# Adding D times x to a scan's output on TensorE instead of VectorE, and making the scan's last multiply by C on VectorE

## The chip, the cores and the metric

The kernel runs as one program on the 8 cores of one Trainium2 chip, one launch. Each core takes half of one of four sequences of 512 tokens; the cores that hold a second half also compute the first half as a prefix. There are no exchanges between cores. The metric is the device time of the slowest core in microseconds (us), here and in all that follows. PE is TensorE (PEld its weight loads), DVE is VectorE, ACT is ScalarE, POOL is GpSimd and SP is SyncE.

## What is computed

The block is a Mamba layer, a mixture-of-experts layer, a second state-space layer and the same mixture-of-experts layer again. The change lies in the Mamba layer, whose core is this (H = 256 channels, 16 states):

```python
xc = _silu(xc)                                   # after the convolution
dBC = xc @ x_proj_w.T
delta = _softplus(delta @ dt_proj_w.T + dt_proj_b)
deltaA = jnp.exp(delta[..., None] * A)
BX = (delta * xc)[..., None] * Bm[:, :, None, :]
_, hs = jax.lax.associative_scan(_scan_combine, (deltaA, BX), axis=1)
y = jnp.einsum('blhn,bln->blh', hs, Cm) + D * xc
out = y * _silu(z) @ out_proj_w.T
return x + out
```

What follows it, the mixture of experts, needs `x + out` normalised before its router and its experts can run.

## The kernel before

`phase_mamba_ffn` handles 512 tokens in two halves of 256, h = 0 and h = 1. Channels lie on the 128 partitions, twice (KD = 2), so that a tile of one half is 128 partitions by 2 x 256 elements, 512 in all. Each half has 16 scan steps, one for each state n; over both halves they are numbered 0 to 31. A step is a relay of all engines:

- ACT makes the decays, two exponentials (`decays`, L1196), some steps ahead.
- PE spreads a row of B over the partitions (`broadcast_B`, L1018) into one of three banks; it is asked for two steps ahead.
- DVE multiplies that bank by u (`inject`, L1340) and runs two scans along the 256 tokens (`scan`, L1351), which write a slot of a ring of four in SBUF, `hs`.
- POOL multiplies the slot by a row of C that a DMA has spread over the partitions (`read_out`, L911), into a slot of `hc`; in half 0 it first keeps the last column (L907).
- PE adds the slot of `hc` to the PSUM bank `yps` with an identity matrix as weights (`accumulate`, L1028).

When half h is summed up, DVE adds D times x in two instructions (`skip`, L1362), one for each 128 channels, out of `yps` into the SBUF tile `y2`, and multiplies `y2` by silu(z) into `g` (`gate`, L1369). PE multiplies `g` by the output weights (`out_proj`, L1044) and DVE adds the result to the residual (`add_output`, L1377), takes its statistics (L558 to L565), POOL the root (L422), and DVE normalises (L570).

Each engine runs its instructions strictly in the order in which the code issues them, and between engines only semaphores hold. The order is written out by hand: in tables keyed by step (`pieces`, `between`, `after_scan` on DVE, `front_pieces` and `ffn_pieces` on PE), other work is laid between the steps. `between` runs between the two scans of a step, `after_scan` behind the second. So `skip(0)` stands after step 18 (n = 2 of half 1) and `gate(0)` inside step 19; PE's `accumulate(16)`, which overwrites `yps`, waits for `skip(0)`; `out_proj(0)` stands on PE behind `accumulate(17)`, and `add_output(0)` on DVE behind step 20 and the inject of step 21.

At the end of the scan DVE runs `weigh(1)` (L626, L632, the gates of the second tile), four of six instructions of `combine(0)` (L653, L656, the weighted sum of the experts), `skip(1)`, `gate(1)`, the other two, and `add_output(1)`. PE runs `accumulate(30)`, `accumulate(31)`, `experts(0, 3)` (L479, L482), `out_proj(1)`, `experts(1, 0)`, `mix(0)` (L489, L496), `experts(1, 1)`, `turn_z(2)` and so on. POOL runs the last `read_out`, `diagonals(1)` (L429), then 13 memsets (L1524) for constants of the next layer, and `scales` (L422).

## Time and profile before

| what | us |
|---|---|
| median of three runs | 249.85 |
| lowest and highest | 249.27, 250.04 |
| the profiled execution's own time | 252.14 |
| its span, on the slowest core (3) | 249.5 |
| spans of the eight cores | 245.6 to 249.5 |

| engine, core 3 | busy us | share of the span |
|---|---|---|
| PE | 203.8 | 82% |
| DVE | 181.8 | 73% |
| ACT | 118.2 | 47% |
| POOL | 94.6 | 38% |

The span counts from the first to the last instruction of a core; the 2.6 us between it and the execution's own time lie around it. Shares over the whole span say little here, since the layers have different bounds: the scan steps fill roughly 35 to 117 us, the first two of the four tiles of experts follow up to 152 us, and the second state-space layer and the last experts take the rest. In rows of an engine's timeline the columns are start, duration (both us), engine, line, operation, output<-input with shapes, and a count xN of instructions merged in one row; in brackets stand the idle time before it and whom it waited for. Two rows can overlap by some hundredths, as the next instruction starts while the one before drains.

### The profile page before, as it was taken

Reading aid. Unit: us, or ns where it says so; the run is one execution under the profiler, and the core shown is the slowest. Engines: PE = TensorE matmul, PEld = TensorE weight load, DVE = VectorE, ACT = ScalarE, POOL = GpSimd, SP = SyncE. Lnnn points to the kernel's source line nnn. Section 1 sums busy time; section 2 is a strip of 40 time slices with the busy share of each in tenths; the row PEclk is TensorE's granted clock in tenths of the full one; section 3 lists DMA queues with packets and bytes.
Section 4 is the critical chain, followed back from the end, with each engine's and each line's share of the span. In section 5 each row is a group of like instructions: output and inputs, shape, how many; then the busy total and the mean of one; then the engine's idle time right before and its main releaser. Section 6 shows DMA issues by size and latency. Waiting matters only on the chain. (4 is left out here: it accounts for less than half of the span.)

```text
span 249.5 us, 3613 instructions; the slowest of 8 cores (245.6 to 249.5 us)
## 1 busy us (share of the span) xinstructions
PE 203.8 (82%) x1214; PEld 132.8 (53%) x1214; DVE 181.8 (73%) x430; ACT 118.2 (47%) x221; POOL 94.6 (38%) x137
## 2 busy tenths in 40 slices
PE   7469989864776778796899997794998999998981
PEld 6258676321211343432466554652787999974641
DVE  1256499999999989999769797649857648266542
ACT  7203699993676224441157432475671125033340
POOL 7033007755445426547964112217088300102011
PEclk9958999999557587999999999999599999999997
DMA  4869474420202020200000000000010100000000
GB/s 106 240 147 287 144 222 119 128 88 0 84 0 84 3 84 1 84 0 0 0 3 0 1 0 4 0 0 0 8 26 22 25 13 3 3 0 0 0 21 22
DMA packets 11420, 12.30 MB, mean 49 GB/s; under 512 B 3718, under 2 KB 9866, under 8 KB 11402
## 3 DMA queue, kind: packets, MB, share of 16 engines
q1 hardware_dynamic: 11402, 12.08, 16.2%
q8 instruction: 9, 0.15, 0.2%
q14 instruction: 9, 0.07, 0.1%
HBM read 11.25 MB, written 0.29 MB: 46 GB/s over the span
## 5 line engine op out<-in xcount | busy, mean ns | idle before, releaser
L911 POOL TENSOR_TENSOR shared_region<-shared_region,m_c_sb 128x512 f32<-128x512 f32 x32 | 40.5, 1266 | 20.1 <-DVE shared_region L1351 19.9
L1028 PE MATMUL m_yps<-shared_region,ident 128*128 128x512 f32 x64 | 40.9, 729 | 6.1 <-DVE m_y L1362 3.7
L1196 ACT ACTIVATE shared_region<-m_delta,m_a_neg 128x256 f32<-128x256 f32 x64 | 27.5, 496 | 14.0 <-DVE shared_region L1351 11.5
L1028 PEld LDWEIGHTS m_yps<-shared_region,ident 128*128 128x128 f32 x64 | 14.5, 231 | 11.4 <-issue 5.0
L656 DVE SCALAR_TENSOR_TENSOR f_acc<-f_s,f_gate,f_acc 128x256 f32<-128x256 f32 x30 | 14.7, 491 | 3.3 <-ACT f_s L532 2.1
L1018 PE MATMUL m_Bps<-m_bc,m_sel 96*128 96x512 bf16 x22 | 9.5, 438 | 8.9 <-DVE shared_region L1351 8.9
L1351 DVE TENSOR_TENSOR_SCAN shared_region<-shared_region,m_carry,m_Bps 128x256 f32<-128x256 f32 x22 | 15.9, 740 | 0.9
L907 POOL COPY m_carry<-shared_region 128x2 f32<-128x2 f32 x16 | 3.0, 185 | 31.7 <-DVE shared_region L1351 31.7
L1340 DVE TENSOR_TENSOR m_Bps<-m_u,m_Bps 128x512 f32<-128x512 f32 x22 | 14.9, 677 | 0.0
L1351 DVE TENSOR_TENSOR_SCAN shared_region<-shared_region,m_Bps 128x256 f32<-128x256 f32 x22 | 14.1, 674 | 0.8
L479 PE MATMUL m_front<-f_parts,f_zh 128*128 128x512 f16 x48 | 14.3, 379 | 0.4 <-ACT f_s L532 0.4
L1018 PEld LDWEIGHTS m_Bps<-m_bc,m_sel 96*128 96x128 bf16 x22 | 2.3, 104 | 21.8 <-DVE shared_region L1351 20.9
L532 ACT ACTIVATE f_s<-m_front,scale_back 128x512 f32<-128x512 f32 x12 | 8.1, 682 | 11.0 <-PE m_front L482 11.0
L978 PE MATMUL m_front<-m_xc,m_w_conv 128*128 128x256 f32 x32 | 10.3, 492 | 3.3 <-DMA m_conv_b<-in_L_attn_a_conv_b 3.3
L2443 DVE SCALAR_TENSOR_TENSOR s_st<-s_st,s_ecs,s_sps 128x64 f32<-128x64 f32 x32 | 6.5, 274 | 7.7 <-PE s_sps L2011 7.7
L83 ACT ACT_TABLE_LOAD x9 | 11.5, 1283 | 0.2
L1795 POOL TENSOR_TENSOR s_rr<-s_ms,shared_region 128x1 f32<-128x1 f32 x2 | 1.1, 546 | 27.6 <-DVE s_ms L2462 27.6
L978 PEld LDWEIGHTS m_front<-m_xc,m_w_conv 128*128 128x128 f32 x32 | 8.0, 255 | 5.3 <-issue 3.6
L1995 PE MATMUL s_yps<-s_e,shared_region 128*32 128x32 f32 x256 | 10.3, 225 | 0.0
L1995 PEld LDWEIGHTS s_yps<-s_e,shared_region 128*32 128x32 f32 x256 | 9.7, 151 | 0.6 <-issue 0.3
L2210 ACT ACTIVATE s_e<-s_dps 128x512 f32<-128x512 f32 x8 | 4.8, 595 | 9.8 <-PE s_dps L1973 9.8
L479 PE MATMUL m_front<-f_parts,f_zl 128*128 128x512 f16 x24 | 9.1, 379 | 0.0
(400 smaller groups left out, 512.6 us busy)
## 6 DMA issues: line engine op xcount, KB each, us to landing
m_c_sb<-m_c_rows SPq DMA_DIRECT2D x8, 512.0 KB, 3.8
split_whole<-in_L_ffn_expert_w SPq DMA_DIRECT2D x8, 256.0 KB, 8.0
s_w_in<-in_L_attn_b_W_in SPq DMA_DIRECT2D x2, 656.0 KB, 7.0
m_w_conv<-in_L_attn_a_conv_w SPq DMA_DIRECT2D x1, 1024.0 KB, 9.6
x_res<-in_L_attn_a_x SPq DMA_DIRECT2D x2, 256.0 KB, 7.2
m_w_in<-in_L_attn_a_in_proj_w SPq DMA_DIRECT2D x1, 512.0 KB, 6.7
s_w_out<-in_L_attn_b_W_out SPq DMA_DIRECT2D x1, 512.0 KB, 9.7
shared_region<-s_y SPq DMA_DIRECT2D x32, 16.0 KB, 1.8
```

The costliest lines, as they stand in the source:

```text
L83: self.nc.scalar.activation(self.out[:, self.n:self.n + 1], self.one[:], func)
L479: nc.tensor.matmul(hps, z_part[:, q, k, :], self.weights.parts[:, j, w_part, k, :], start=(k == 0 and z_part is self.zh and w_part == 0), ...
L532: nc.scalar.activation(self.s[:, q, EB * j:EB * (j + 1), :].rearrange("p e n -> p (e n)"), self.h_bank(unit), ACT.Silu, scale=self.scale.b ...
L656: ins = nc.vector.scalar_tensor_tensor(acc, self.s[:, q, e, :], gate, acc, ALU.mult, ALU.add)
L911: nc.gpsimd.tensor_tensor(hc[:, step % NHC], hs[:, step % NHS], bc_mid(c_sb[:, quad % 2, n % NCQ, :], KD), ALU.mult).then_inc(s_hc, 1)
L978: mm = nc.tensor.matmul(bank_of(h, CV)[:, m * TH:(m + 1) * TH], w_conv[:, j, k, m * P:(m + 1) * P], xc[:, k, h * TH + j:h * TH + j + TH], ...
L1018: nc.tensor.matmul(bx[step % len(bx)], sel[:, n, :], bc_mid(bc3[:, h, :], KD), start=True, stop=True).then_inc(s_B, 1)
L1028: nc.tensor.matmul(yps[:].rearrange("p k t -> p (k t)"), ident[:], hc[:, step % NHC].rearrange("p k t -> p (k t)"), start=(n == 0), stop=( ...
L1196: ins = nc.scalar.activation(dA[:, step % NDA, m, :], delta[:, h, m, :], ACT.Exp, scale=a_neg[:, m, n:n + 1])
L1340: nc.vector.tensor_tensor(bank, u[:, h], bank, ALU.mult).then_inc(s_bx, 1)
L1351: ins = nc.vector.tensor_tensor_scan(hs[:, step % NHS, m, :], dA[:, step % NDA, m, :], bx[step % len(bx)][:, m, :], carry[:, n, m:m + 1] i ...
L1995: mm = nc.tensor.matmul(yps[i * Q:(i + 1) * Q, j, c * Q:(c + 1) * Q], xbd[:, m, c].rearrange("p i q g -> p (i q) g")[:, :, NG * j + i], e[ ...
```

## The change

1. `skip(h)` is taken out of DVE. In its place PE adds D times x into `yps` by two matmuls of 128x256 each for each half, whose weights are diagonal matrices of D and whose moving operand is `xs`: `accumulate_skip(0)` behind step 10 of half 0, `accumulate_skip(1)` behind step 5 of half 1 (behind `accumulate(19)`).
2. POOL makes the diagonals once, in front of `ffn.constants`, one product of 128x256, in a buffer that is free until later.
3. `gate(h)` multiplies `yps` out of PSUM by silu(z). `gate(0)` moves from inside step 19 to where `skip(0)` was. `accumulate(16)` waits for `gate(0)`.
4. The product with C of step 31 moves from POOL to DVE (`read_out_last`), directly behind the scan. POOL's `diagonals(1)` follows its product of step 30.
5. `gate(1)` stands behind two, not four, instructions of `combine(0)`.

```diff
+        skip_diag = ffn.diag[:, 1]
...
+            def skip_diagonals():
+
+                pool.wait_ge(s_wa, 32)
+                nc.gpsimd.tensor_tensor(skip_diag, bc_mid(ident[:], KD), bc_last(d_skip[:], P), ALU.mult).then_inc(s_dd, 1)
+
...
             residual(1)
+            skip_diagonals()
             ffn.constants(pool)
...
-            for n in range(NS):
+            for n in range(NS - 1):
                 read_out(1, n)
...
                 if n == 0:
 
-                    pe.wait_ge(*(s_y2, 1) if h else (s_sz, 1))
+                    pe.wait_ge(*(s_g, 1) if h else (s_sz, 1))
...
+            def accumulate_skip(h):
+
+                pe.wait_ge(s_xs, KD * (h + 1))
+                pe.wait_ge(s_dd, 1)
+                for k in range(KD):
+                    nc.tensor.matmul(yps[:, k, :], skip_diag[:, k, :], xs[:, h, k, :], start=False, stop=False,
+                                     skip_group_check=True)
...
-                            6: lambda: x_proj(1), 8: lambda: dt_proj(1)}
+                            6: lambda: x_proj(1), 8: lambda: dt_proj(1), 10: lambda: accumulate_skip(0)}
...
-            ffn_pieces = {3: lambda: out_proj(0), 7: lambda: turn_z(0),
+            ffn_pieces = {3: lambda: out_proj(0), 5: lambda: accumulate_skip(1), 7: lambda: turn_z(0),
...
-            def skip(h):
-
+            def gate(h):
                 dve.wait_ge(s_hcu, NS * (h + 1))
-                for m in range(KD):
-                    ins = nc.vector.scalar_tensor_tensor(y2[:, m, :], xs[:, h, m, :], d_skip[:, m:m + 1],
-                                                         yps[:, m, :], ALU.mult, ALU.add)
-                ins.then_inc(s_y2, 1)
-
-            def gate(h):
-                dve.wait_ge(s_y2, h + 1)
                 dve.wait_ge(s_sz, h + 1)
-                nc.vector.tensor_tensor(g[:], y2[:], sz[:, h], ALU.mult).then_inc(s_g, 1)
+                nc.vector.tensor_tensor(g[:], yps[:], sz[:, h], ALU.mult).then_inc(s_g, 1)
+
+            def read_out_last():
+
+                step, quad = 2 * NS - 1, 2 * NS // NCQ - 1
+                dve.wait_ge(s_scan, step + 1)
+                dve.wait_ge(s_cs[quad % 2], 16 * (quad // 2 + 1))
+                dve.wait_ge(s_hcu, step - NHC + 1)
+                dve.wait_ge(s_hc, step)
+                nc.vector.tensor_tensor(hc[:, step % NHC], hs[:, step % NHS],
+                                        bc_mid(c_sb[:, quad % 2, NCQ - 1, :], KD), ALU.mult).then_inc(s_hc, 1)
...
-            after_scan = {2: lambda: skip(0), 9: lambda: ffn.take_logits(dve, 0), 10: lambda: ffn.find_ties(dve),
+            after_scan = {2: lambda: gate(0), 9: lambda: ffn.take_logits(dve, 0), 10: lambda: ffn.find_ties(dve),
...
-            between = {2: lambda: split.low(dve, 2), 3: lambda: gate(0), 4: lambda: split.low(dve, 3),
+            between = {2: lambda: split.low(dve, 2), 4: lambda: split.low(dve, 3),
...
+            read_out_last()
             ffn.weigh(dve, 1)
-            ffn.combine(dve, 0, stop=4)
-            skip(1)
+            ffn.combine(dve, 0, stop=2)
             gate(1)
-            ffn.combine(dve, 0, start=4)
+            ffn.combine(dve, 0, start=2)
             add_output(1)
```

## Rows read from the trace of the kernel before

**Rows 1.** The cores' spans and mean granted clock: the two slowest.

```profile
core 3: 249.5 us, clock 0.910
...
core 6: 249.0 us, clock 0.903
```

**Rows 2.** Timeline of DVE, core 3, around the end of half 0's output.

```profile
81.88 0.84 DVE L1362 SCALAR_TENSOR_TENSOR m_y<-m_xs,m_d_skip,m_yps 128x256 f32<-128x256 f32 x2
...
89.77 0.69 DVE L1377 TENSOR_TENSOR x_res<-x_res,m_front 128x512 f32<-128x512 f32 x1 [0.51 <-PE m_front L1044]
```

**Rows 3.** Timeline of DVE, core 3, behind the last scan.

```profile
117.11 1.27 DVE L632 SCALAR_TENSOR_TENSOR f_gate<-f_rank,f_wt 128x8 f32<-128x8 f32 x1
...
118.67 1.83 DVE L656 SCALAR_TENSOR_TENSOR f_acc<-f_s,f_gate,f_acc 128x256 f32<-128x256 f32 x3
120.43 0.86 DVE L1362 SCALAR_TENSOR_TENSOR m_y<-m_xs,m_d_skip,m_yps 128x256 f32<-128x256 f32 x2
121.33 0.69 DVE L1369 TENSOR_TENSOR m_g<-m_y,m_sz 128x512 f32<-128x512 f32 x1
121.94 1.00 DVE L656 SCALAR_TENSOR_TENSOR f_acc<-f_s,f_gate,f_acc 128x256 f32<-128x256 f32 x2
124.17 0.69 DVE L1377 TENSOR_TENSOR x_res<-x_res,m_Bps 128x512 f32<-128x512 f32 x1 [1.24 <-PE m_Bps L1044]
```

**Rows 4.** Timeline of PE, core 3, behind the last scan.

```profile
118.41 1.13 PE L1028 MATMUL m_yps<-shared_region,ident 128*128 128x512 f32 x2 [1.15 <-POOL shared_region L911]
119.37 0.59 PE L479 MATMUL m_front<-f_parts,f_zh 128*128 128x512 f16 x2
...
122.07 1.99 PE L1044 MATMUL m_Bps<-m_w_out,m_g 128*128 128x256 f32 x8 [1.03 <-DVE m_g L1369]
```

**Rows 5.** Busy time by stretch, core 3: stretch, its length; PE, PEld, DVE, ACT, POOL; granted clock, DMA.

```profile
84.00:86.00 2.00, 2.00 (x5) 0.69 (x4) 1.99 (x4) 0.56 (x2) 0.52 (x1) 0.50 0.03 8
126.00:152.00 26.00, 24.86 (x139) 14.54 (x137) 20.76 (x57) 14.30 (x29) 9.06 (x21) 1.00 0.00 1
175.00:222.00 47.00, 45.97 (x558) 41.30 (x558) 28.41 (x81) 17.98 (x33) 13.92 (x11) 0.94 0.05 13
```

**Rows 6.** Timeline of PE, core 3, around the end of half 0's output.

```profile
82.87 2.05 PE L1028 MATMUL m_yps<-shared_region,ident 128*128 128x512 f32 x2 [3.72 <-DVE m_y L1362]
...
86.84 2.82 PE L1044 MATMUL m_front<-m_w_out,m_g 128*128 128x256 f32 x8
```

**Rows 7.** Timeline of PE, core 3: a pair of 128x256 matmuls, and the two places.

```profile
39.88 1.02 PE L978 MATMUL m_turn_bank<-m_xc,m_w_conv 128*128 128x256 f32 x4
...
61.98 0.61 PE L1018 MATMUL m_mix_bank<-m_bc,m_sel 96*128 96x512 bf16 x1 [0.70 <-DVE shared_region L1351]
...
93.18 0.39 PE L1018 MATMUL m_Bps<-m_bc,m_sel 96*128 96x512 bf16 x1 [1.37 <-DVE shared_region L1351]
```

**Rows 8.** Timeline of POOL, core 3, behind the last scan.

```profile
117.09 1.26 POOL L911 TENSOR_TENSOR shared_region<-shared_region,m_c_sb 128x512 f32<-128x512 f32 x1 [1.01 <-DVE shared_region L1351]
118.45 0.65 POOL L429 TENSOR_TENSOR f_diag<-ident,f_gate 128x256 f32<-128x256 f32 x1
119.66 5.32 POOL L1524 MEMSET shared_region<- 128x8 f32 x13 [0.55 <-PE m_yps L1028]
126.22 0.70 POOL L422 TENSOR_TENSOR f_rstd<-f_ve,f_half 128x2 f32<-128x2 f32 x1 [1.25 <-DVE f_ve L565]
```

**Rows 9.** Timeline of DVE, core 3, ahead of the scan.

```profile
22.02 1.52 DVE L235 SCALAR_TENSOR_TENSOR s_w_in_parts<-s_w_in 128x1312 f16<-128x1312 f32 x1 [0.79 <-DMA s_w_in<-in_L_attn_b_W_in]
```

**Rows 10.** One line's instructions, core 3: shortest/median/longest in ns, first and last start.

```profile
L632 DVE SCALAR_TENSOR_TENSOR f_gate<-f_rank,f_wt x6: 167/167/1266, 113.9 to 234.0; 128x8 f32<-128x8 f32 x6
```

**Rows 11.** Busy time by stretch, core 0, columns as for core 3.

```profile
118.00:120.00 2.00, 2.00 (x6) 0.67 (x5) 1.93 (x6) 0.00 (x0) 1.76 (x12) 0.50 0.00 0
```

**Rows 12.** Timeline of PE, core 0, behind the last scan.

```profile
116.45 1.66 PE L1028 MATMUL m_yps<-shared_region,ident 128*128 128x512 f32 x2 [1.15 <-POOL shared_region L911]
...
120.61 1.89 PE L1044 MATMUL m_Bps<-m_w_out,m_g 128*128 128x256 f32 x8
```

More of the change, by code:

```diff
@@ L795, in phase_mamba_ffn @@
         s_hcu = sem("hc_used")
-        s_y2 = sem("y2_ready")
+        s_dd = sem("skip_diagonals_ready")
         s_g = sem("g_ready")
```

## The prediction, made before the changed kernel was built or run

> **What bounds the kernel now.** I read the spans of the cores first: core 3 is the slowest at 249.5 us, core 6 follows at 249.0 [rows 1], so all that follows is worked out on core 3. The timelines of the engines came next, around the two places that the change touches. Through the scan steps DVE runs without a gap; it has one, 0.51 us, in front of `add_output(0)`, where it waits for `out_proj(0)` on PE [rows 2]. Behind the last scan DVE has a second gap, 1.24 us, in front of `add_output(1)` [rows 3], and there PE itself has stood still for 1.03 us because `g` came late from DVE [rows 4]. Last I read the busy time by stretch: from 126 to 152 us PE is busy 24.86 of 26 us and from 175 to 222 us 45.97 of 47 [rows 5]. From `out_proj(1)` on PE sets the pace, and DVE, ACT and POOL wait upon it or follow at fixed distances. So the change is worth what it moves the start of `out_proj(1)` on PE, 122.07 us before [rows 4]. All that is won ahead of it must come through there.
>
> **Half 0: `skip(0)` goes, and little comes of it.** The two instructions of `skip(0)` take 0.84 us as a row and DVE is free for the next some 0.76 us after their start at 81.88 [rows 2]. `gate(0)` reads PSUM instead of SBUF. No row of before has this product from this bank; the nearest is `add_output`, which also takes one 128x512 operand from PSUM and one from SBUF, at 0.69 us, and the gate out of SBUF takes 0.69 too [rows 3]. I take 0.69, with no gain or loss for the gate itself; the ends are 0.59 and 0.79, a tenth on each side, since both neighbours agree. DVE therefore comes to `add_output(0)` 0.76 us earlier, at 88.5. But PE is what it waits for there. `accumulate(16)` starts at 82.87, 0.15 us behind the end of `skip(0)` at 82.72 [rows 2, 6]. In the changed kernel it waits for `gate(0)`, which ends at 81.88 + 0.69 = 82.57, so it starts at 82.72: 0.15 us earlier. Behind it are queued a spread of B, `accumulate(17)` and `out_proj(0)`, which starts at 86.84 and lasts 2.82 us, all at the half clock, granted 0.50 there [rows 5, 6]. This queue keeps its length, so DVE restarts 0.15 us earlier, not 0.76; its wait grows from 0.51 to about 1.1 us. The gain carried on is 0.15 us.
>
> **The matmuls that take over the skip.** Two 128x256 matmuls of this kind appear as four instructions in 1.02 us, of which PE is held 0.87 [rows 7]; at the half clock that is about 1.7. The first pair lies behind step 10, in front of a spread of B that had waited 0.70 us for the scan, the second in front of one that had waited 1.37 [rows 7]. The second hides whole. The first sticks out by 0.2 at full clock and by 1.0 at half, but the spread it delays is asked for a step ahead, so some 2 us of scan lie behind it and DVE doesn't see it. I take nothing for both; if that cover were gone the first would cost up to 1.0. `accumulate_skip` waits for `xs` and the diagonals, both made tens of microseconds before. The diagonals cost POOL what `diagonals` costs, 0.65 us [rows 8], ahead of the scan, where DVE is soon to stand 0.79 us for a DMA anyway [rows 9]; `ffn.constants` is queued behind it and needed only by the routing. Nothing, at most 0.65.
>
> **The end of the scan, step by step.** This is where the gain lies.
> - The last product with C. On POOL it starts at 117.09 and lasts 1.26 us [rows 8], and `accumulate(31)` starts at 118.41 [rows 4]. On DVE it has two SBUF operands of 128x512, as the old gate, 0.69 us [rows 3]. It starts at about the same 117.08, so it ends at 117.77, 0.58 before POOL did; with the hand-over to PE at 0.06 us as before, `accumulate(31)` starts at about 117.83, and with the 0.15 us from half 0 at 117.68. That is 0.73 us earlier. POOL's product of step 30 is over a microsecond before, so its wait costs nothing.
> - `weigh(1)` behind it. L632 takes 1.27 us for a 128x8 tile and ends just as POOL's product does [rows 3, 8]. With no product on POOL it should cost 0.17, as at least half of its six occurrences do [rows 10]. I take 1.1 saved, against 0.69 us that the new product adds to DVE.
> - `combine(0)`, two of its six, and `gate(1)`. From 117.6: `weigh` to 117.9, the first product 0.35, the second 0.5 (two take 1.00 [rows 3]), up to 0.35 more beside POOL's `diagonals(1)`, since three took 1.83 beside it [rows 3, 8]. That is 118.8 to 119.1. `gate(1)` also waits for `accumulate(31)`, whose record lasts 1.13 us [rows 4], to 118.81 and some 0.1 of semaphore. So the gate runs from about 119.0 to 119.7.
> - PE. `experts(0, 3)` starts 0.96 us behind `accumulate(31)` and ends, by the gap of 1.03 in front of 122.07, at 121.04 [rows 4]; that is 2.63 us from the start of `accumulate(31)`. From 117.68 it ends at 120.31 by its last record; its slot is free somewhat sooner, about 120.15, as the next one overlaps the tail. `g` is there at 119.7. So `out_proj(1)` starts at 120.15 instead of 122.07: **1.92 us** earlier, 0.15 from half 0, 0.58 from the product, 1.03 from the stall and 0.16 from the overlap with the matmul before it.
>
> What is late next? DVE has four instructions of `combine(0)` behind the gate, 2.0 us, to 121.7; `out_proj(1)` ends about 122.1, so DVE still waits, and `mix(0)` on PE isn't due before 123.5. On POOL the 13 memsets wait for `accumulate(31)`, so they move by 0.73 only: from 119.66 to 118.93, and end at 124.25 [rows 8]. The root L422 is due 1.92 earlier, at 124.30. They fit with 0.05 us to spare: of the 1.25 us that POOL stood there [rows 8] nearly all is used. A further gain at `out_proj(1)` would be eaten there until other slack gives.
>
> The Trainium skill bears on this sum at one point (page "SBUF — State Buffer", section "SBUF: two separate sides"): DVE and GpSimd share a port pair under an exclusive lock, and a DVE instruction with two SBUF inputs is blocked whole by a GpSimd instruction that reads SBUF. L632 at 1.27 us, ending with POOL's product, agrees [rows 3, 8]. By that rule the gate out of PSUM can't be blocked, and the new product could be if a POOL product were still running; none is. If the rule didn't hold here, L632 would stay at 1.27, the gate would end near 120.8 and the gain would be 1.3 instead of 1.92.
>
> **The sum.** The profiled execution took 252.14 us, so 252.14 - 1.92 = 250.2. The median of the runs shown is 249.85, 2.3 below the profiled one, and I carry the same difference to it: 249.85 - 1.92 = **247.9 us**.
>
> **The rivals.**
> - *Low clock takes the gain back.* On core 0 the same stretch ran at a granted 0.50 [rows 11]: `accumulate(31)` took 1.66 us and `out_proj(1)` started 4.16 us behind it, with no wait for `g` [rows 12]. On core 3 that was 3.66 us with the stall [rows 4]. If the half clock strikes core 3 or 6 in the changed kernel, `out_proj(1)` starts at 117.68 + 4.16 = 121.84, a gain of 0.2: 249.6. For it: five of the eight cores have it before, of which core 0 stands here for all. Against it: PE idles less in front, since its gap of 1.15 us [rows 4] shrinks to about 0.4. Chance 0.13. The Trainium skill (page "TensorE: Matmul & The Clock Gate", Part 1) has activity release the clock and idleness bring the half rate back; [rows 11, 12] agree.
> - *Slower.* The same mechanism going on: the low stretch begins at `accumulate(31)` and also covers `out_proj(1)` and what follows. Each microsecond of it costs half of one on a PE that sets the pace. With 1.92 us in hand it loses from 3.8 us of low clock on; the stretch around `out_proj(0)` lasted from 82.87 to about 88.5, 5.6 us [rows 5, 6], and would cost 2.8: 249.85 + 0.9 = 250.7. Chance 0.07.
> - *A wait in place of the stall.* `gate(1)` is late (L632 stays blocked, `diagonals(1)` blocks `combine`), or POOL's memsets hold the root up: part of the 1.03 stays and the gain is 0.9 to 1.4, 248.5 to 249.0. Chance 0.15. For it: 0.05 us of slack on POOL. Against: 0.45 on the gate, and 0.9 us of PE work in front of `turn_z(2)`.
> - *More than the sum.* Fewer idle gaps keep the clock up in stretches where PE sets the pace (it is 0.94 from 175 to 222 us [rows 5], 47 x 0.06 = 2.8 us below full), or cores like core 0 lose their low stretch: gain 2.4 to 3.5, 246.4 to 247.4. Chance 0.12.
> - *The diagonal matmuls don't hide*, so that the skip is only moved from one engine to another: the first pair delays B as above, up to 1.0, 248.9 from my forecast. Chance 0.03.
>
> **How the numbers follow.** The forecast has 0.50. The range must leave out no more than 2 in 10: from the low end of "more" to the price of the low clock, 246.4 to 249.7, which leaves out the slower case and part of the others' edges. This kernel's runs can tell about 0.3%, 0.75 us, from no change. Faster than 249.1: forecast 0.50, more 0.12, wait 0.15, B 0.03, together 0.80. Within 0.3%: the low clock, 0.13. Slower by over 0.3%: 0.07; it ends at 250.7, just past the bound of 250.6.
>
> **What would show each step.** L1362 gone, and DVE's wait at `add_output(0)` grown to 1.1 us with `add_output(0)` itself only 0.15 earlier against its step. L632 at 0.2 us, the new product at 0.69, the gate at 0.69. `accumulate(31)` 0.7 us behind the last scan's end instead of 1.4, no wait of `out_proj(1)` for `g`, and 2.5 us between the two. POOL's wait in front of L422 near zero. From there on everything at the old distances. It would be wrong if the granted clock in 116 to 122 us of the slowest core is 0.5, if the gate shows a wait on PE longer than 0.3 us, or if the distance from `out_proj(1)` to the end changes by more than half a microsecond.

## The result: 246.88 us, and the profile of the changed kernel

The changed kernel takes 246.88 us (246.82 to 247.18) beside 249.94 (249.27 to 250.58) for the kernel before, run on the same chip: a ratio of 0.987, 95% interval 0.9837 to 0.9902. The forecast was 247.9, so 1.0 us more was gained than the sum held. Lines below 900 kept their numbers; the gate is now L1377, the last product with C on DVE is L1386, and `accumulate`, `out_proj`, `add_output`, the scan and POOL's read-out are L1036, L1060, L1395, L1367 and L913. (In the expectations VectorE, TensorE and GpSimd are the DVE, PE and POOL of the profile.) The time lies in the stated range, but nearer to the middle of the band that the prediction gave to "more than the sum" (246.4 to 247.4) than to the forecast.

The cores' spans, columns as in [rows 1]: the one that is now slowest, and core 3, on which the prediction was worked out.

```profile
core 3: 242.4 us, clock 0.940
...
core 5: 245.1 us, clock 0.927
```

Timeline of DVE on core 5, around the end of half 0 and behind the last scan ([rows 2, 3] before):

```profile
80.17 0.67 DVE L1377 TENSOR_TENSOR m_g<-m_yps,m_sz 128x512 f32<-128x512 f32 x1
...
87.69 0.69 DVE L1395 TENSOR_TENSOR x_res<-x_res,m_front 128x512 f32<-128x512 f32 x1 [0.93 <-PE m_front L1060]
...
114.97 0.69 DVE L1386 TENSOR_TENSOR shared_region<-shared_region,m_c_sb 128x512 f32<-128x512 f32 x1
...
115.78 0.17 DVE L632 SCALAR_TENSOR_TENSOR f_gate<-f_rank,f_wt 128x8 f32<-128x8 f32 x1
...
116.25 0.71 DVE L656 SCALAR_TENSOR_TENSOR f_acc<-f_s,f_gate,f_acc 128x256 f32<-128x256 f32 x1
116.89 0.68 DVE L1377 TENSOR_TENSOR m_g<-m_yps,m_sz 128x512 f32<-128x512 f32 x1
117.49 2.11 DVE L656 SCALAR_TENSOR_TENSOR f_acc<-f_s,f_gate,f_acc 128x256 f32<-128x256 f32 x4
120.19 0.69 DVE L1395 TENSOR_TENSOR x_res<-x_res,m_Bps 128x512 f32<-128x512 f32 x1 [0.60 <-PE m_Bps L1060]
```

Timeline of PE on core 5, the same two places ([rows 6, 4] before):

```profile
80.98 2.05 PE L1036 MATMUL m_yps<-shared_region,ident 128*128 128x512 f32 x2 [3.54 <-DVE m_g L1377]
...
84.95 2.64 PE L1060 MATMUL m_front<-m_w_out,m_g 128*128 128x256 f32 x8
...
115.72 1.13 PE L1036 MATMUL m_yps<-shared_region,ident 128*128 128x512 f32 x2 [0.54 <-DVE shared_region L1386]
116.68 0.59 PE L479 MATMUL m_front<-f_parts,f_zh 128*128 128x512 f16 x2
...
118.19 1.89 PE L1060 MATMUL m_Bps<-m_w_out,m_g 128*128 128x256 f32 x8
```

Timeline of POOL on core 5 ([rows 8] before):

```profile
116.03 0.66 POOL L429 TENSOR_TENSOR f_diag<-ident,f_gate 128x256 f32<-128x256 f32 x1 [2.02 <-DVE f_gate L632]
116.97 5.33 POOL L1542 MEMSET shared_region<- 128x8 f32 x13 [0.28 <-PE m_yps L1036]
122.40 0.70 POOL L422 TENSOR_TENSOR f_rstd<-f_ve,f_half 128x2 f32<-128x2 f32 x1
```

All that the prediction drew for this place is there. L632 takes 0.17 us and not 1.27. The gate out of PSUM takes 0.67 to 0.68. `out_proj(1)` starts with no wait for `g`, 118.19 - 115.72 = 2.47 us behind `accumulate(31)` (3.66 in [rows 4], 4.16 in [rows 12]). The root L422 starts with no idle time in front of it.

One core's times are shifted by when its loads land, so I measure by stages. This table is worked out from the timelines of all eight cores, as their mean in us: from the first scan to `add_output(0)`, on to `accumulate(31)`, on to `out_proj(1)`, on to the end of the core's span, and the sum. "Low" counts the cores with over 4 us in the third stage. The experiments stand in it too. The stages come from one profiled execution of each kernel, the time is a median of several; for e4 the profiled execution, at 246.47, was the fastest of nine. The experiments ran on other chips, where the kernel before took 250.11 (e1 to e4), 250.22 (e5 to e8), 250.85 (e9 to e11) and 250.53 us (e12), so times are compared by their ratio to it. The medians leave out executions in which the cores of one die ran slower at a lower granted clock (two of six of e7, at 254.7 and 261.8, one of twelve of e2, and one of the kernel before).

| kernel | to add_output(0) | to accumulate(31) | to out_proj(1) (low) | to end | sum | median time |
|---|---|---|---|---|---|---|
| before | 53.85 | 28.63 | 3.97 (5) | 127.10 | 213.56 | 249.94 |
| after | 53.70 | 28.02 | 2.47 (0) | 126.50 | 210.69 | 246.88 |
| e1_read_out_only | 53.81 | 28.02 | 2.82 (0) | 126.29 | 210.95 | 247.9 |
| e2_pool_last | 53.68 | 28.63 | 3.32 (4) | 126.42 | 212.06 | 248.93 |
| e3_four_parts | 53.68 | 28.02 | 3.02 (0) | 126.71 | 211.43 | 247.52 |
| e4_three_more | 53.80 | 28.02 | 2.47 (0) | 126.44 | 210.72 | 248.03 |
| e5_one_more | 53.62 | 28.40 | 2.69 (1) | 127.16 | 211.86 | 248.38 |
| e6_add_later | 54.93 | 26.66 | 2.48 (0) | 126.70 | 210.76 | 247.59 |
| e7_busy_half0 | 52.86 | 28.01 | 2.48 (0) | 126.86 | 210.21 | 246.87 |
| e8_busy_ssd | 53.77 | 28.02 | 2.48 (0) | 127.52 | 211.78 | 248.13 |
| e9_experts_ahead | 53.59 | 28.02 | 1.91 (0) | 126.99 | 210.50 | 246.8 |
| e10_busy_ssd_twice | 53.70 | 28.02 | 2.48 (0) | 126.46 | 210.66 | 247.17 |
| e11_half0_and_tail | 52.86 | 28.01 | 1.91 (0) | 127.13 | 209.92 | 247.03 |
| e12_all | 52.86 | 28.01 | 1.91 (0) | 126.58 | 209.35 | 246.09 |

The change takes 2.87 us off the sum: 0.15 ahead of `add_output(0)`, 0.61 up to `accumulate(31)`, 1.50 up to `out_proj(1)` and 0.60 behind it. The last item is one that the prediction ruled out, and the third is larger than it was on core 3, where 3.66 became 2.48. The times of e4 alone spread over 2.6 us, so effects below 1 us are judged by the stages.

### The profile page after: what moved, and what is told of

It reads as the page before. It is cut to its first block and busy times, and to the rows that moved or that the text cites. A ratio compares the mean times of both kernels' runs of the same rounds, so it can differ in the third digit from the quotient of the medians.

```text
span 245.1 us, 3629 instructions; the slowest of 8 cores (242.4 to 245.1 us)
## 1 busy us (share of the span) xinstructions
PE 201.6 (82%) x1222; PEld 133.1 (54%) x1222; DVE 180.9 (74%) x427; ACT 118.1 (48%) x221; POOL 93.9 (38%) x137
## 5 line engine op out<-in xcount | busy, mean ns | idle before, releaser
L913 POOL TENSOR_TENSOR shared_region<-shared_region,m_c_sb 128x512 f32<-128x512 f32 x31 | 39.3, 1267 | 18.8 <-DVE shared_region L1367 18.6
L1036 PE MATMUL m_yps<-shared_region,ident 128*128 128x512 f32 x64 | 37.7, 677 | 5.3 <-DVE m_g L1377 3.5
L1036 PEld LDWEIGHTS m_yps<-shared_region,ident 128*128 128x128 f32 x64 | 13.6, 218 | 10.4 <-issue 4.8
L656 DVE SCALAR_TENSOR_TENSOR f_acc<-f_s,f_gate,f_acc 128x256 f32<-128x256 f32 x30 | 14.7, 492 | 3.2 <-ACT f_s L532 2.0
L1367 DVE TENSOR_TENSOR_SCAN shared_region<-shared_region,m_carry,m_Bps 128x256 f32<-128x256 f32 x22 | 15.8, 740 | 0.9
L1367 DVE TENSOR_TENSOR_SCAN shared_region<-shared_region,m_Bps 128x256 f32<-128x256 f32 x22 | 14.1, 674 | 0.8
L986 PE MATMUL m_front<-m_xc,m_w_conv 128*128 128x256 f32 x32 | 9.8, 474 | 0.7 <-ACT m_xc L1179 0.7
```

The lines of the kernel that those rows point to most:

```text
L656: ins = nc.vector.scalar_tensor_tensor(acc, self.s[:, q, e, :], gate, acc, ALU.mult, ALU.add)
L913: nc.gpsimd.tensor_tensor(hc[:, step % NHC], hs[:, step % NHS], bc_mid(c_sb[:, quad % 2, n % NCQ, :], KD), ALU.mult).then_inc(s_hc, 1)
L986: mm = nc.tensor.matmul(bank_of(h, CV)[:, m * TH:(m + 1) * TH], w_conv[:, j, k, m * P:(m + 1) * P], xc[:, k, h * TH + j:h * TH + j + TH], ...
L1036: nc.tensor.matmul(yps[:].rearrange("p k t -> p (k t)"), ident[:], hc[:, step % NHC].rearrange("p k t -> p (k t)"), start=(n == 0), stop=( ...
L1367: ins = nc.vector.tensor_tensor_scan(hs[:, step % NHS, m, :], dA[:, step % NDA, m, :], bx[step % len(bx)][:, m, :], carry[:, n, m:m + 1] i ...
```

## The experiments

### What each part of the change is worth: e1, e2, e3

e1 is the kernel before with the two quieter parts alone:

```diff
-            for n in range(NS):
+            for n in range(NS - 1):
                 read_out(1, n)
...
+            read_out_last()
             ffn.weigh(dve, 1)
-            ffn.combine(dve, 0, stop=4)
+            ffn.combine(dve, 0, stop=2)
             skip(1)
             gate(1)
-            ffn.combine(dve, 0, start=4)
+            ffn.combine(dve, 0, start=2)
```

> The kernel before with the last read-out on VectorE and two experts added ahead of skip(1); D times x stays on VectorE (skip 0.86 us, then gate 0.69 us, in both halves). My steps (parts counted one by one): half 0 unchanged, so the last accumulate starts 0.58 us earlier and not 0.73; L632 falls from 1.27 us to about 0.17; from the last accumulate to out_proj(1) it is 2.47 + 0.90 = about 3.4 us in place of 3.66 (cores with a low clock: 4.16), and the time is 249.9 - 0.6 - 0.3 to 0.6 = 248.7 to 249.0 us. Rival, the two parts are worth nothing as long as skip(1) stands on VectorE: 249.6 us or more. The 0.30 us in which VectorE stands ahead of combine(2) should stay, if its place in the order of instructions sets it (VectorE has one instruction more than before, not three fewer).

DVE and then PE of core 4 in e1:

```profile
118.53 0.69 DVE L1369 TENSOR_TENSOR m_g<-m_y,m_sz 128x512 f32<-128x512 f32 x1
```

```profile
116.45 1.12 PE L1028 MATMUL m_yps<-shared_region,ident 128*128 128x512 f32 x2 [0.54 <-DVE shared_region L1378]
...
119.27 1.99 PE L1044 MATMUL m_Bps<-m_w_out,m_g 128*128 128x256 f32 x8 [0.18 <-DVE m_g L1369]
```

247.9 us, ratio 0.9907 (0.9877 to 0.9938). The stage up to `accumulate(31)` is shorter by 0.61 with this alone, and the low clock in the tail is gone on all cores. I had 3.4 us for the next stage; it is 2.82. `skip(1)` still stands ahead of the gate with its 0.9 us, yet costs only 0.35 there, since PE is at `experts(0, 3)` until 119.1 anyway. The stand of 0.30 us ahead of `combine(2)` did not stay, against what was written. So these parts carry 2.61 of the 2.87 us, and moving D times x to PE, the part that names the change, adds 0.26 to them. Up to `out_proj(1)`, where all three do their work, it is 1.80 of 2.26, so 0.46 for D times x: 0.11 ahead of `add_output(0)` and 0.35 at the gate. The other 0.81 us of e1 lie behind `out_proj(1)`, against 0.60 in the changed kernel, and are no work of these parts (e5 and the second layer, below). By the ratios e1 keeps 0.93 of the 1.30 per cent; the intervals overlap.

e2 is the changed kernel with the last product with C back on POOL, e3 the changed kernel with four experts ahead of the gate again:

```diff
-            for n in range(NS - 1):
+            for n in range(NS):
                 read_out(1, n)
...
-            read_out_last()
```

> The changed kernel with its last read-out back on GpSimd. My step (c), that this move alone starts the last accumulate 0.58 us earlier: the last accumulate comes 0.6 us later than in the changed kernel, L632 stands at about 1.27 us again, and the time is 246.9 + 0.6 = 247.5 us, with 2.47 us from the last accumulate to out_proj(1) unless VectorE is late at the gate. Rival A, the low clock at the tail comes back on most cores and takes another 0.3 to 0.5 us: 247.9 us. Rival B, the port lock at L632 (1.1 us more) makes VectorE the late one at the gate: the distance grows to 3 us or more and the time is over 248 us. Rival C, the move is worth nothing: 246.9 us.

```diff
-            ffn.combine(dve, 0, stop=2)
+            ffn.combine(dve, 0, stop=4)
             gate(1)
-            ffn.combine(dve, 0, start=2)
+            ffn.combine(dve, 0, start=4)
```

> The changed kernel with four experts added ahead of gate(1) again, as before the change. My working: two more adds of 0.5 us stand ahead of the gate, which is now free right when the last accumulate ends: out_proj(1) 1.0 us later, distance 3.5 us, time 247.9 us. Rival, the two adds only change place with the wait for out_proj(1), and what waits for combine(0) comes as early as it did: 246.9 to 247.2 us.

DVE and then PE of core 1 in e2, at the low clock:

```profile
114.02 1.27 DVE L632 SCALAR_TENSOR_TENSOR f_gate<-f_rank,f_wt 128x8 f32<-128x8 f32 x1
```

```profile
115.32 1.76 PE L1036 MATMUL m_yps<-shared_region,ident 128*128 128x512 f32 x2 [1.15 <-POOL shared_region L913]
...
119.48 1.89 PE L1060 MATMUL m_Bps<-m_w_out,m_g 128*128 128x256 f32 x8
```

PE of core 0 in e2, at the high clock, and of core 5 in e3:

```profile
114.11 1.12 PE L1036 MATMUL m_yps<-shared_region,ident 128*128 128x512 f32 x2 [1.15 <-POOL shared_region L913]
...
116.59 1.89 PE L1060 MATMUL m_Bps<-m_w_out,m_g 128*128 128x256 f32 x8
```

```profile
118.63 1.99 PE L1060 MATMUL m_Bps<-m_w_out,m_g 128*128 128x256 f32 x8 [0.39 <-DVE m_g L1377]
```

e2 takes 248.93 us (ratio 0.9942, 0.992 to 0.9963), over the 247.5 of my step and the 247.9 of rival A. The 0.61 us came back to the digit, L632 is at 1.27, and rival A holds on four of the eight cores: 4.16 us in place of 2.48, the same matmuls at the low clock. That is 0.85 us as a mean of the cores, where rival A had 0.3 to 0.5. L632's 1.27 us cost nothing here, where `accumulate(31)` is late as well: on the cores with the high clock DVE still waits 0.18 us for it ahead of the gate. So rival B falls. Between e2 and the changed kernel PE's wait ahead of `accumulate(31)` is what differs on PE, 1.15 us against 0.54. With 1.15 (before and e2) nine of sixteen cores have the low clock behind it; with 0.54 (the changed kernel, e1, e3 to e8 and e10) one of 72. Why it is some cores and not others is open.

e3 takes 247.52 us (ratio 0.9905, 0.9871 to 0.994). The gate comes 1.1 us later, `out_proj(1)` 0.55. I expected 1.0 and had not taken off the 0.6 us by which the gate is early in the changed kernel (117.57 against 118.19). The theory's sign was right, its size double.

### The 0.3 us that no step accounted for: e4, e5

Before the change DVE stands still ahead of `combine(2)` and waits for nothing that the trace shows, on all eight cores; after it, it doesn't. Core 3 before, then core 3 after:

```profile
140.70 0.08 DVE L611 DVE_READ_ACCUMULATOR f_picked<-f_rank,f_lg 128x1 f32 x1
141.09 0.35 DVE L653 TENSOR_SCALAR f_acc<-f_s,f_gate 128x256 f32<-128x256 f32 x1 [0.30 <-issue]
```

```profile
134.02 0.08 DVE L611 DVE_READ_ACCUMULATOR f_picked<-f_rank,f_lg 128x1 f32 x1
134.04 0.35 DVE L653 TENSOR_SCALAR f_acc<-f_s,f_gate 128x256 f32<-128x256 f32 x1
```

Both experiments add memsets of one column near the start of DVE's work, three in e4 and one in e5:

```diff
+            for i in range(3):
+                nc.vector.memset(pad[:, i:i + 1], 0.0)
             dve.wait_ge(s_ae, 1)
```

> The changed kernel with three small memsets (a column of 128 x 1 each) added near the start of VectorE's work, where it waits for a load. It tests the 0.3 us that were gained behind out_proj(1) and that no step of mine accounts for: before, VectorE stood 0.30 us ahead of combine(2) without waiting for anything that the trace shows. Theory, the place in the order of VectorE's instructions sets where it stands (the change took three away), so three more bring it back: 0.30 us ahead of combine(2), f_y of tile 2 0.3 us later, time 247.2 us. Rival, the stand came from what other engines did at that time: none here, time 246.9 us.

Core 3 in e4, at the second step of the scan:

```profile
34.24 1.26 DVE L1368 TENSOR_TENSOR_SCAN shared_region<-shared_region,m_Bps 128x256 f32<-128x256 f32 x2 [0.52 <-ACT shared_region L1213]
```

The stand ahead of `combine(2)` did not come back, so the theory as written fell: f_y of tile 2 came 25.90 us behind `out_proj(1)`, as in the changed kernel. But a new stand of 0.5 us appeared ahead of the scan of the second step, in this kernel alone and on all its cores. Little of it is carried on: `add_output(0)` is 0.10 us later as a mean of the cores. The ratio is 0.9918 (0.9888 to 0.9948), some 1.2 us over the changed kernel, which the stages of its fastest execution do not show; what made the others slower is open. I had counted by the trace's rows. Counted in the program, where a second wait of an instruction is an instruction of its own, the change takes one away and not three, and the two places are numbers 322 and 66. That gave e5 its theory.

> The changed kernel with one small memset of 128 x 1 (and not three) near the start of VectorE's work. Counted with the waits that are instructions of their own, L653 of combine(2) is instruction 322 of VectorE before the change, 321 after it, 325 with the last read-out alone and 324 with three more memsets; only 322 showed the stand of 0.30 us. With three more memsets the scan of step 1 was instruction 66 and started 0.51 us late, in no other kernel was it. 322 - 66 is 256. Theory, a block of instructions begins at a number that is 2 above a multiple of 64 (or of 256) and the first one waits for the fetch if VectorE is not busy: here L653 is 322 again, so VectorE stands 0.3 us ahead of it, f_y of tile 2 comes 26.25 us behind out_proj(1) in place of 25.91, the time is 247.2 us, and the scan of step 1 starts on time. Rival, no tie to the number: 25.91, 246.9 us.

Core 3 in e5:

```profile
94.50 0.75 DVE L1368 TENSOR_TENSOR_SCAN shared_region<-shared_region,m_carry,m_mix_bank 128x256 f32<-128x256 f32 x1 [0.46 <-issue]
...
137.79 0.35 DVE L653 TENSOR_SCALAR f_acc<-f_s,f_gate 128x256 f32<-128x256 f32 x1 [0.30 <-issue]
```

One instruction more, and the 0.30 us stand ahead of L653 again, which is number 322 once more; f_y of tile 2 is at 26.26 (forecast 26.25; 25.92 in the changed kernel, 26.30 before). A third place showed up that I had not listed: a scan 0.46 us late, and that scan is number 194. 66, 194 and 322 lie 128 apart. The scans that are number 130 (before and after the change) and 258 (in e5) start on time. Counted by the trace's own records of DVE, waits included, the stands are at 60, 188 and 316, the same distance. So the theory holds in that the number matters, and misses in the spacing, which is 128 and not 64 or 256. The number alone is not enough: in the changed kernel record 316 is an L656 that starts 0.05 us behind the L653 before it, and record 60 is a wait that DVE passes at once. The Trainium skill (page "Runtime: NRT & Kernel Launch", section "Instruction fetch mechanics") has an engine's instructions arrive in blocks of 256, the crossing "mostly hidden". The trace agrees that there are places and that most cost nothing, and differs on the spacing. That a fetch is what happens there is an inference; the runs show only that the stands go and come with the number.

The time is 248.38 us (ratio 0.9914, 0.9887 to 0.9942), 1.1 over the changed kernel by the ratios, where I expected 0.3. The sum is longer by 1.17: 0.38 at the scan, 0.22 by one core that fell to the low clock in the tail, and 0.66 behind `out_proj(1)`, less 0.08 ahead of `add_output(0)`. Of the 0.66, 0.34 stand at `combine(2)`. Another 0.26 is a wait of DVE for PE's `s_yps` in the second layer, 0.48 us as a mean of the cores and 0.22 in the changed kernel.

### What holds up half 0: e6, e7

e6 puts `add_output(0)` and its statistics one scan step later, and POOL's root too:

```diff
-                if n == 4:
+                if n == 5:
                     add_output(0)
...
-                if n == 5:
+                if n == 6:
                     ffn.scales(pool, 0)
```

> The changed kernel with add_output(0) and its statistics one step of the scan later (step 5), and GpSimd's root one step later (step 6). My step (a) said that half 0 gives only 0.15 us, as VectorE then waits for out_proj(0), 0.93 us on core 5. Theory: with a step of other work ahead of it the wait is gone, the last accumulate starts 0.6 to 0.9 us earlier against gate(0), and the time is 246.9 - 0.7 = 246.2 us. Rival, GpSimd's root now comes too late for normalise(0) in step 7 and VectorE waits there instead: 246.9 us or more.

DVE on core 6 in e6:

```profile
90.56 0.68 DVE L1395 TENSOR_TENSOR x_res<-x_res,m_front 128x512 f32<-128x512 f32 x1
...
95.94 0.73 DVE L570 TENSOR_SCALAR f_z<-x_res,f_mv,f_rstd 128x256 f32<-128x256 f32 x2 [0.61 <-POOL f_rstd L422]
```

The wait for `out_proj(0)` is gone and one for POOL's root stands in its place: the rival. The two stages together take 81.59 us against 81.72. The 0.76 us that DVE was spared in half 0 could not be had by moving the work that waits.

e7 fills PE's wait ahead of `accumulate(16)`:

```diff
+                if step == NS + 2:
+                    keep_busy(nc, turn_bank[:, 0:P], ident, 14)
                 if step >= 2:
                     accumulate(step - 2)
```

> The changed kernel with 14 products of 128 x 128 of the identity on TensorE (some 0.21 us each at the high clock) in the 3.54 us in which it waits for gate(0). It tests whether that idle time is what brings out_proj(0) at clock 0.50 (2.19 to 3.12 us by core). Theory: the clock stays up, out_proj(0) takes about 1.9 us on all cores and comes after two accumulates that take 1.0 us and not 2.0, so add_output(0) starts 0.5 to 1.0 us earlier against gate(0), and the time is 246.3 us. Rival A, the clock before the idle time was low as well (matmuls of 1.9 us for two), so 3 us of work don't raise it in time: nothing is gained, and the added products delay the accumulate: 246.9 to 247.5 us.

PE on core 0 in e7:

```profile
77.63 3.29 PE L65 MATMUL m_turn_bank<-ident 128*128 128x128 f32 x28
81.34 1.10 PE L1036 MATMUL m_yps<-shared_region,ident 128*128 128x512 f32 x2 [0.42 <-DVE m_g L1379]
...
83.35 1.89 PE L1060 MATMUL m_front<-m_w_out,m_g 128*128 128x256 f32 x8
```

`accumulate` takes 1.10 us and not 2.05, `out_proj(0)` 1.89 on every core, and `add_output(0)` starts 0.84 us earlier: 52.86 against 53.70. So PE's low clock behind this wait was what limited half 0. Rival A's premise was true, the clock was low ahead of the wait too, yet with the wait filled it was up behind it on every core. Core 0, ahead of the wait and in it, columns as in [rows 5]:

```profile
72.00:76.00 4.00, 3.17 (x6) 1.24 (x6) 3.82 (x7) 4.00 (x8) 2.05 (x3) 0.50 0.06 15
77.60:81.30 3.70, 3.32 (x29) 3.10 (x28) 3.61 (x6) 1.35 (x4) 1.71 (x2) 1.00 0.03 8
```

At the end 0.36 is given back: in the second layer the decays come 59.55 us behind `out_proj(1)` and not 59.08, as the longer low stretch described next is on seven cores here and on three in the changed kernel. The sum is 0.48 shorter. The time is 246.87 us (ratio 0.9852, 0.9814 to 0.989), 0.45 below the changed kernel by the ratios, which lies within the noise.

### The second layer's low clock: e8, e10

Behind PE's wait of 3.77 us for DVE's `s_v` the clock was low in the kernel before on all cores. Busy time by stretch on core 0, columns as in [rows 5]: before, then after, each 48 to 58 us behind `out_proj(1)`.

```profile
168.60:178.60 10.00, 6.21 (x29) 5.20 (x30) 9.04 (x15) 5.56 (x12) 3.82 (x1) 0.66 0.01 3
```

```profile
166.00:176.00 10.00, 6.24 (x38) 5.25 (x37) 9.66 (x17) 5.60 (x11) 3.82 (x1) 0.83 0.03 6
```

Cores 0, 1, 2, 6 and 7 have the shorter low stretch now; on cores 3 to 5 it is as long as before. The longer one begins inside PE's wait, the shorter one behind it. Core 0 inside the wait before, then right behind it after:

```profile
171.60:173.40 1.80, 0.00 (x0) 0.00 (x0) 1.80 (x2) 0.00 (x0) 1.53 (x1) 0.50 0.00 0
```

```profile
170.60:171.20 0.60, 0.60 (x3) 0.55 (x4) 0.53 (x3) 0.00 (x0) 0.00 (x0) 1.00 0.00 0
```

What the longer one costs is a wait of DVE for PE's first products behind it, on all eight cores before and on cores 3 to 5 after. Core 0 before, then core 3 after; on core 0 after L2377 has no wait:

```profile
175.37 0.42 DVE L2359 TENSOR_TENSOR s_gw<-s_pp,s_yps 128x256 f32<-128x256 f32 x1 [0.58 <-PE s_yps L1908]
```

```profile
169.89 0.42 DVE L2377 TENSOR_TENSOR s_gw<-s_pp,s_yps 128x256 f32<-128x256 f32 x1 [0.59 <-PE s_yps L1926]
```

e8 fills PE's wait for `s_v`, e10 also the next one:

```diff
             sum_angles()
+            keep_busy(nc, decay_banks[1][:, 0:P], ident, 16)
             next_token()
...
             turn_bc()
+            keep_busy(nc, decay_banks[1][:, 0:P], ident, 6)
             prefix_state()
```

> The changed kernel with 16 products of the identity on TensorE in the 3.76 us in the second layer in which it waits for VectorE's s_v. Behind that wait the clock was 0.50 for 6.8 us on all cores before the change, and after it on three of eight, 3.4 us on the others; I count about 0.25 to 0.6 us of the gain to that. Theory: with TensorE busy there no core has the low clock behind it, the decays (milestone at 58.84 to 59.5 us behind out_proj(1)) come about 0.5 us earlier on all cores, the time is 246.3 us. Rival, the work behind it is not limited by TensorE: clock up, milestone as it was, 246.9 us.

> The run with the 16 products in the second layer, and six more in TensorE's next wait, 1.34 us for GpSimd's s_xpre. The 16 products took the low clock away from 50 to 57 us behind out_proj(1) and gained 1.77 us at the decays, but it came at 62 to 67 us instead, behind that second wait, and the end was 1.0 us later than in the changed kernel. Theory, the second wait brings it: with it filled, no low clock up to the end of the span's main part, the decays at 57.3, and the milestone in the next stage at 72 us or less in place of 73.48: 245.5 to 246.5 us. Rival, the clock falls in that place or a little later anyway, whatever TensorE does in this wait: 248 us as before.

Core 0, from 48 to 58 and from 60 to 68 us behind `out_proj(1)`: e8, then e10.

```profile
165.10:175.10 10.00, 9.85 (x84) 9.10 (x84) 9.66 (x17) 5.55 (x11) 3.85 (x1) 1.00 0.03 7
177.10:185.10 8.00, 6.66 (x97) 5.86 (x96) 2.90 (x9) 3.06 (x6) 8.00 (x7) 0.79 0.10 24
```

```profile
163.40:173.40 10.00, 9.85 (x85) 9.11 (x84) 9.66 (x17) 5.56 (x11) 3.85 (x1) 1.00 0.03 6
175.40:183.40 8.00, 7.58 (x116) 6.72 (x114) 4.10 (x16) 3.48 (x7) 8.00 (x7) 1.00 0.10 23
```

PE on core 0 in e8, between the two stretches:

```profile
179.06 2.23 PE L1962 MATMUL s_fps<-s_br,s_xpre 128*128 128x64 f32 x16 [1.34 <-POOL s_xpre L1793]
```

e8: the clock is up and the decays come at 57.31 in place of 59.08, but PE is now early enough to wait 1.34 us for POOL's `s_xpre`, falls to the low clock behind that wait, and ends 1.02 us later than the changed kernel (time 248.13, ratio 0.9928, 0.9899 to 0.9956). e10: with the second wait filled there is no low stretch in either place, yet the stage takes 126.46 against 126.50, and the time is 247.17. Of e10's theory the clock part holds and the time part falls. The matmul that reads `s_xpre` starts 62.02 us behind `out_proj(1)` on core 0 of the changed kernel and 62.00 in e8 and e10, each time right behind POOL's product. POOL on core 0, the changed kernel and then e10:

```profile
176.56 3.39 POOL L1793 TENSOR_TENSOR s_xpre<-s_xg,s_ww 128x512 f32<-128x512 f32 x2 [6.36 <-DVE s_ww L2385]
```

```profile
173.96 3.38 POOL L1793 TENSOR_TENSOR s_xpre<-s_xg,s_ww 128x512 f32<-128x512 f32 x2 [6.38 <-DVE s_ww L2387]
```

They end 61.9 us behind `out_proj(1)` (at 118.04 and 115.39) in both, and the chain of work that ends last runs through that matmul at the same distances from there on. So decays that come 1.77 us earlier find POOL, and DVE ahead of it, where they were. A low stretch is worth only what it delays past the next wait: on cores 3 to 5 of the changed kernel, with the longer one, `s_xpre` is there at 62.6 and the stage takes 126.9 us; on the others it is 61.9 to 62.2 and 126.3.

### A better version: e9, e11, e12

```diff
+            experts(0, 3)
             accumulate(2 * NS - 2)
             accumulate(2 * NS - 1)
-            experts(0, 3)
```

> The changed kernel with TensorE's last experts of tile 0 (experts(0, 3)) ahead of the last two accumulates and not between them and out_proj(1). In the changed kernel gate(1) ended 0.6 us before out_proj(1) started, and the four_parts and read_out_only runs moved out_proj(1) by 0.55 and 0.35 us for 1.1 and 0.9 us of work ahead of the gate. Theory: the 2.47 us are TensorE's own (accumulate and experts), so the gate is not what ends last, and with the experts ahead out_proj(1) starts right behind the gate: distance 1.9 us in place of 2.47. GpSimd's 5.33 us of memsets keep their place, so its root comes 4.75 us behind out_proj(1) in place of 4.21, and half or more of the gain is lost there (normalise at 5.5 in place of 4.95; TensorE reaches turn_z(2) later than that at present): 246.5 to 246.9 us. Rival, the experts do not fit into the waits ahead of the last two accumulates and push the last one back by as much: 246.9 us.

PE and POOL of core 1 in e9:

```profile
116.16 1.13 PE L1036 MATMUL m_yps<-shared_region,ident 128*128 128x512 f32 x2 [0.53 <-DVE shared_region L1386]
118.07 1.99 PE L1060 MATMUL m_Bps<-m_w_out,m_g 128*128 128x256 f32 x8 [0.78 <-DVE m_g L1377]
```

```profile
122.84 0.70 POOL L422 TENSOR_TENSOR f_rstd<-f_ve,f_half 128x2 f32<-128x2 f32 x1
```

1.91 us in place of 2.47 on all cores, and the gate is what ends last again: the 2.47 was PE's own work. The root comes 4.77 us behind `out_proj(1)` as forecast, but f_y of tile 2 only 0.11 later than in the changed kernel. The end gives 0.49 back, and most of that is not the root: the longer low stretch of the second layer, and DVE's wait of 0.58 us with it, is on all eight cores. 246.8 us, ratio 0.9861 (0.9826 to 0.9897), not told from the changed kernel's 0.987.

e11 is e7 and e9 with POOL's long memset (3.5 of the 5.33 us) moved behind the diagonals of tile 2; e12 is e11 with both fillers of e10. `clear` takes the first and last of its 13 memsets here.

```diff
-            const.clear(pool)
+            const.clear(pool, 0, 12)
             ffn.scales(pool, 1)
...
             ffn.diagonals(pool, 2)
+            const.clear(pool, 12, 13)
             ffn.rms(pool, 1)
```

> The changed kernel with the 14 products ahead of gate(0) (0.84 us earlier at out_proj(1) in their own run), the experts of tile 0 ahead of the last two accumulates, and GpSimd's longest memset (3.5 us of the 5.33) moved behind its diagonals of tile 2, into a wait of 4.1 us, so that its root no longer waits behind the memsets. Theory: scan to out_proj(1) 84.2 - 0.85 - 0.55 = 82.8 us, what follows as in the changed kernel (126.5) but for the place where the low clock falls in the second layer: 245.5 to 246.0 us. Rival, the low clock comes back in the tail, as in the run with the read-out on GpSimd, and takes 0.5 us or more: over 246.3 us.

> The half0_and_tail run and both fillers of the second layer together. From their own runs, as means of the eight cores: first scan to out_proj(1) 82.8 us (changed kernel 84.2), and 126.5 to 126.6 us from there to the end, with no low clock between 50 and 70 us behind out_proj(1) (the half0_and_tail run alone had 127.1 there, with clock 0.50 for up to 7 us). Theory, the parts add: 209.3 us from the first scan to the end against 210.7 in the changed kernel, and 245.5 us. Rival, the clock falls somewhere else, as in the run with one filler: over 246.5 us.

e11 has 82.8 us from the first scan to `out_proj(1)` as forecast, and the root at 4.15, but DVE's wait of 0.58 us for `s_yps` again on all eight cores (end stage 127.13), and 247.03 us (ratio 0.9851, 0.9805 to 0.9896). e12 has 126.58 there and the shortest sum, 209.35 (forecast 209.3). Its time is 246.09 us (245.39 to 246.75), ratio 0.9819 (0.9792 to 0.9846), over the forecast of 245.5 and 0.8 us below the changed kernel's 246.88. By the ratios it is 1.3 below, as by the sums (209.35 against 210.69); the intervals of the two ratios just overlap.

## Why the prediction came out as it did

- *Half 0, 0.15 us.* The step is right where it was worked out: `accumulate(16)` and `out_proj(0)` start 0.18 us earlier, counted from the first scan, on every core. At `add_output(0)` the same figure is partly luck. The mean gained is 0.15, but `out_proj(0)` lasts differently long from core to core and execution to execution, so core 3 gained 0.46 there and core 4 lost 0.32; before, four of the eight cores had no wait at `add_output(0)` at all. On core 5 the wait is 0.93 now. e7 adds why: what keeps PE there is the low clock, which a filled wait removes.
- *The matmuls of the skip hide.* Yes: the scan of step 18 starts 43.86 us behind the first scan before and after, and e1, which has none of them, has the same 28.02 us in the next stage. The gate out of PSUM took 0.67, within 0.59 to 0.79.
- *The last product, 0.58 us.* Measured 0.61, with and without the skip's move (e1, e2).
- *L632, 1.1 us.* It fell to 0.17 as forecast, since POOL had no product then. That moved DVE, not the end: e2 keeps 1.27 and has the same 2.48 us on the cores with the high clock. But `accumulate(31)` is 0.61 later there, which gives DVE room; what 1.27 us would cost beside the early `accumulate(31)` no run shows.
- *The stall and the 2.47 us.* 2.47 on every core. From `add_output(0)` to `out_proj(1)` core 3 gained 0.62 + 1.18 = 1.80 us, against 0.58 + 1.03 + 0.16 = 1.77. With its 0.46 ahead of that it comes to 2.26 against 1.92, and only the mean 0.15 in its place would bring the two together. The slack of the gate, taken as 0.45, was 0.6.
- *What is late next.* POOL's memsets now end right before the root; it came 4.21 us behind `out_proj(1)` against 4.15 on core 3, and 4.77 once `out_proj(1)` moved on (e9).
- *"From there on everything at the old distances."* This step failed. The rest is 0.60 us shorter, past the half microsecond that I had named as the bound. 0.38 of it lies up to f_y of tile 2, where the stand of 0.30 ahead of `combine(2)` is gone; e5 shows that this stand hangs on an instruction's number, which the change lowered by one; it was in the trace of before as an idle time with "issue" behind it, and I passed over it because the stretch was to keep its length. The remaining 0.22 goes with the shorter low stretch of the second layer on five cores, which took DVE's wait of 0.58 us for `s_yps` away there. Earlier arrival is not what shortened it: e7 and e9 arrive there as early as the changed kernel or 0.1 us later, and have the longer one on seven and on eight cores, while e5 arrives as late as before and has it on one, though its shorter one still leaves DVE 0.48 us as a mean. What decides where the low stretch falls stays open, so this part of the gain is luck.
- *The rivals.* "Low clock takes the gain back" was priced from the right rows, but the change goes the other way: it halves the wait, and the low clock left the tail of the five cores that had it (1.68 us each, 4.16 to 2.48). That is the second half of "more than the sum", to which I gave 0.12, and the measured time lies in its band: 246.88, where the sum had 247.9. e2 shows the case against: with the wait at 1.15 it stays on half the cores.

## What to carry to other kernels

Take a change with several parts apart before crediting its name: here one product moved to the engine that asks for it, and a gate put ahead of two additions, gave eight tenths of what was won up to `out_proj(1)`. An idle time marked "issue" in front of one instruction is worth a test with one instruction more or less, for a small edit far away can move it onto the path or off it. When a wait of PE is shortened or filled, look for the next wait and its clock before booking the gain.

## What the runs showed of the hardware

- DVE stood 0.30 us ahead of instruction 322 of its program (before, e5), 0.46 ahead of 194 (e5) and 0.52 ahead of 66 (e4), 128 apart, waiting for nothing that accounts for it. Not every instruction of such a number shows a stand. One memset of a column (e5) put two of them on the path, 0.38 and 0.34 of the 1.17 us by which the sum grew.
- In the tail a wait of PE of 1.15 us was followed by the low level (0.50, 1.2 GHz) on nine of sixteen cores, one of 0.54 us on one of 72, `accumulate(31)` and the experts behind it taking 4.16 in place of 2.48 us. In the second layer the low level began inside the wait of 3.77 us before the change, and behind it on five cores after; only in the first case did it cost DVE 0.58 us. Matmuls of the identity in a wait kept or brought the level to 1.00 behind it (e7, e10), and in e8 the low level came behind the next wait instead. The Trainium skill (page "TensorE: Matmul & The Clock Gate", Part 1) has idleness bring the half rate back, and these rows agree.
